# Attention stage of a graph network: groups of 512 edges handled two at a time

**Profile.** How to read it: one execution, slowest core, us unless ns; L and a number is a source line. 1 busy time by engine, 2 the same in 40 slices (tenths; PEclk the granted TensorE clock), 3 DMA queues, 4 the chain that set the end, 5 groups by cost and what they waited for, 6 DMA issues and landing times.

```text
span 8162.8 us, 109596 instructions
## 1 busy us (share of the span) xinstructions
PE 6204.3 (76%) x26411; PEld 4486.5 (55%) x26412; DVE 5445.4 (67%) x17043; ACT 998.0 (12%) x3142; POOL 5965.3 (73%) x6318
## 2 busy tenths in 40 slices
PE   6888888888777777777777777777777777777777
PEld 5777777777544444454445444544545454444455
DVE  6888888888666666666666666666666666666666
ACT  3333333333300000000010000000001000000001
POOL 6777777777477777777757777777776777777775
PEclk6555555555666666656666666666666666666656
DMA  6444444444333333333333333333334333333333
GB/s 164 130 130 132 130 130 130 130 130 123 105 112 112 113 110 113 110 113 110 109 118 113 110 113 113 110 113 110 113 102 126 111 113 110 113 113 110 113 110 101
DMA packets 388865, 953.69 MB, mean 117 GB/s; under 512 B 118848, under 2 KB 165872, under 8 KB 388308
## 3 DMA queue, kind: packets, MB, share of 16 engines
q0 software_dynamic: 300288, 820.39, 34.0%
q1 hardware_dynamic: 81956, 127.65, 5.2%
q10 hardware_dynamic: 6356, 3.20, 0.2%
HBM read 919.67 MB, written 31.13 MB: 116 GB/s over the span
## 4 chain that ended last, share of the span: by engine, by line
POOL 65%; issue 23%; PE 4%; DVE 3%; DMA 2%; POOLq 1%; DVEq 1%; ACT 0%; ACTq 0%; SPq 0%
POOL G L736 65%; DMA G<-gat_rows,idx 2%; PE ps L1762 1%; PE ps L1724 1%; POOLq L731 0%; DVE weighted L1256 0%; PE ps L1814 0%; PE ps L1815 0%; PE ps L1867 0%; PE ps L1759 0%; DVEq L1108 0%; PE ps L1751 0%; POOLq L734 0%; ACTq L801 0%; DMA gat_rows<-ring 0%
## 5 line engine op out<-in xcount | busy, mean ns | idle before, releaser
L736 POOL DMA_INDIRECT G<-mp_rows,idx x4692 | 4436.5, 946 | 1567.9 <-issue 1426.3
L1867 PE MATMUL ps<-selw,G 128*128 128x32 f32 x9384 | 1871.2, 370 | 1336.5 <-DVE selw L1536 1336.5
L1867 PEld LDWEIGHTS ps<-selw,G 128*128 128x128 f32 x9384 | 1809.9, 296 | 1459.4 <-issue 1439.6
L1855 PE MATMUL ps<-weighted,ring 128*128 128x512 f32 x2346 | 2130.6, 1063 | 8.3 <-DVE weighted L1474 8.3
L1509 DVE TENSOR_TENSOR pen<-ps,G 128x1024 f32<-128x1024 f32 x588 | 718.5, 1222 | 2057.9 <-issue 1664.4
L736 POOL DMA_INDIRECT G<-gat_rows,idx x1564 | 1487.8, 951 | 493.0 <-issue 455.7
L1855 PEld LDWEIGHTS ps<-weighted,ring 128*128 128x128 f32 x2346 | 706.5, 331 | 609.4 <-issue 599.7
L949 ACT ACTIVATE gate<-logit,params 128x8 f32<-128x8 f32 x588 | 177.0, 301 | 5635.4 <-DVE logit L1524 5635.3
L1762 PE MATMUL ps<-sel,weighted 128*128 128x32 f32 x3128 | 748.8, 404 | 0.0
L1474 DVE TENSOR_TENSOR weighted<-ps,dhc 128x1024 f32<-128x1024 f32 x588 | 712.3, 1211 | 48.0 <-PE ps L1844 45.7
L1515 DVE SCALAR_TENSOR_TENSOR pen<-pen,ps 128x1024 f32<-128x1024 f32 x588 | 716.6, 1219 | 3.4 <-issue 3.1
(11 more groups left out here) (203 smaller groups left out, 5763.8 us busy)
## 6 DMA issues: line engine op xcount, KB each, us to landing
G<-mp_rows,idx POOLq DMA_INDIRECT x4692
ring<-rel_dst SPq DMA_DIRECT2D x98, 512.0 KB
ring<-rel_dst_tiles SPq DMA_DIRECT2D x288, 128.0 KB
G<-gat_rows,idx POOLq DMA_INDIRECT x1564
mp_rows<-acc SPq DMA_DIRECT2D x36, 512.0 KB, 2.9
gat_rows<-ring SPq DMA_DIRECT2D x16, 384.0 KB, 5.1
ring<-in_x SPq DMA_DIRECT2D x48, 64.0 KB, 1.7
out<-ring SPq DMA_DIRECT2D x12, 256.0 KB, 2.3
```

The lines of the kernel that those rows point to most:

```text
L736: pool.indirect_dma_start(out=Grows[:, u, t, :], out_offset=None, in_=table, in_offset=bass.IndirectOffsetOnAxis(ap=columns(stage, off)[:, ...
L1855: i = mm(PP[off // 2 % 2][:, GE * j:GE * j + GE], ownT[:, off % U + j, :], spread[:, b + j, :], start=True, stop=True)
L1867: i = mm(PS[4 + off // 2 % 2][:, W * j:W * j + W], Grows[:, off % U + j, t, 0:D], selw[:, b + j, W * t:W * t + W], start=(t == 0), stop=(t ...
```

**Starting point.**

| | us |
|---|---|
| median of 3 runs | 8164.21 |
| lowest, highest | 8163.22, 8165.97 |
| the profiled execution | 8164.56 |
| its span | 8162.8 |
| TensorE, VectorE, GpSimd, ScalarE busy (whole span) | 6204.3, 5445.4, 5965.3, 998.0 |

**Computes.**

```python
xh = (x @ W).reshape(-1, H, C)                      # H = 4 heads, C = 32
xi = xh[dst]
xj = xh[src]
alpha = (xi * a_i).sum(-1) + (xj * a_j).sum(-1)
alpha = jax.nn.leaky_relu(alpha, SLOPE)
amax = jax.ops.segment_max(alpha, dst, num_segments=N)
ex = jnp.exp(alpha - amax[dst])
denom = jax.ops.segment_sum(ex, dst, num_segments=N)
alpha = ex / (denom[dst] + 1e-16)
msg = xj * alpha[..., None]
out = jax.ops.segment_sum(msg, dst, num_segments=N)
```

**Patch.** VectorE's and ScalarE's operations of the attention stage work on two groups at once (`n` is 2, and 1 for an odd last group), the semaphores move by two, and each engine's list goes in steps of two groups. Not paired are mx, mxs, the reduction e8s and the updates of running maximum and accumulator. TensorE's matmuls are the same in number and size, in another order. On VectorE the interleaving by `gat_order` is replaced by a list written out. The number of row buffers (8) stays. The message-passing layers are not touched.

```diff
             def gat_pen(k0, off, done=gat):
 
+                n, b = count(k0, off, done), off % 4
                 if reached(k0, off, 2, done):
-                    act.wait_ge(done["mx"], k0 + (off - 1))
-                act.wait_ge(done["selT"], k0 + (off + 1))
-                nc.scalar.activation(pen[:, off % 2, :], selT16[:, off % 4, :], ACT.Identity, bias=negbig[:, 0:1],
-                                     scale=BIG).then_inc(done["pen"], 1)
+                    act.wait_ge(done["mx"], k0 + off)
+                act.wait_ge(done["selT"], k0 + (off + n))
+                nc.scalar.activation(pen[:, 0:n, :], selT16[:, b:b + n, :], ACT.Identity, bias=negbig[:, 0:1],
+                                     scale=BIG).then_inc(done["pen"], n)
 
...
             def gat_selT(k0, off, done=gat):
+                n, b = count(k0, off, done), off % 4
                 if reached(k0, off, 4, done):
-                    dve.wait_ge(done["e8"], k0 + (off - 3))
-                    dve.wait_ge(done["pen"], k0 + (off - 3))
-                dve.wait_ge(*done["offsets"](0, k0, off))
-                make_selT(k0, off, selT16, P, pF[:, 1:2], done["selT"])
+                    dve.wait_ge(done["e8"], k0 + (off - 2))
+                    dve.wait_ge(done["pen"], k0 + (off - 2))
+                if b == 0:
+                    dve.wait_ge(*done["offsets"](0, k0, off))
+                v.tensor_scalar(selT16[:, b:b + n, :], relbc16[:, off % U:off % U + n, :], pF[:, 1:2], None,
+                                ALU.is_equal).then_inc(done["selT"], n)
 
             def gat_sel(k0, off, done=gat):
+                n, u = count(k0, off, done), off % U
                 if reached(k0, off, U, done):
-                    dve.wait_ge(done["nd"], k0 + (off - U + 1))
-                make_sel(k0, off, done["sel"])
+                    dve.wait_ge(done["nd"], k0 + (off - U + 2))
+                rel8 = rel_all[:, bass.ds(k0 * T + off * T, n * T)].unsqueeze(2).to_broadcast([P, n * T, W])
+                v.tensor_tensor(sel[:, u:u + n, :].rearrange("p j (t n) -> p (j t) n", t=T),
+                                iotaF[:, 0:W].unsqueeze(1).to_broadcast([P, n * T, W]), rel8,
+                                ALU.is_equal).then_inc(done["sel"], n)
 
 
...
+            def tops(k0, off, done):
+
+                n, b = count(k0, off, done), off % 4
+                return n, mx[:, b:b + n, 1:2], sm[:, b:b + n, :, :], sm16[:, b:b + n, :, :]
+
             def gat_ma(k0, off, done=gat):
-                m = mx[:, off % 4, :]
-                dve.wait_ge(done["mxs"], 2 * k0 + (2 * off + 2))
-                v.scalar_tensor_tensor(sm[:, off % 4, 0, 1:2], m[:, 1:2], SLOPE, m[:, 1:2], ALU.mult,
-                                       ALU.max).then_inc(done["ma"], 1)
-
+                n, m, parts, parts16 = tops(k0, off, done)
+                dve.wait_ge(done["mxs"], 2 * k0 + (2 * off + 2 * n))
+                v.scalar_tensor_tensor(parts[:, :, 0, 1:2], m, SLOPE, m, ALU.mult, ALU.max).then_inc(done["ma"], n)
 
...
             def gat_rhs(k0, off, done=gat):
 
+                n, m, parts, parts16 = tops(k0, off, done)
                 if reached(k0, off, 2, done):
-                    dve.wait_ge(done["e8"], k0 + (off - 1))
-                dve.wait_ge(done["r2"], k0 + (off + 1))
-                m = sm[:, off % 4, :, :]
-                v.tensor_tensor(rhs16[:, off % 2, :, :].rearrange("p s (a h) -> p s a h", h=H),
-                                dh[:, :].unsqueeze(1).unsqueeze(1).to_broadcast([P, S, 2, H]),
-                                m.unsqueeze(3).to_broadcast([P, S, 2, H]), ALU.mult).then_inc(done["rhs"], 1)
-                v.tensor_tensor(dg[:, off % 2, :, :], dn[:, :].unsqueeze(1).to_broadcast([P, S, W]),
-                                m[:, :, 1:2].to_broadcast([P, S, W]), ALU.mult).then_inc(done["dg"], 1)
+                    dve.wait_ge(done["e8"], k0 + off)
+                dve.wait_ge(done["r2"], k0 + (off + n))
+                each = parts.rearrange("p j s a -> p (j s) a")
+                v.tensor_tensor(rhs16[:, 0:n, :, :].rearrange("p j s (a h) -> p (j s) a h", h=H),
+                                dh[:, :].unsqueeze(1).unsqueeze(1).to_broadcast([P, n * S, 2, H]),
+                                each.unsqueeze(3).to_broadcast([P, n * S, 2, H]), ALU.mult).then_inc(done["rhs"], n)
+                v.tensor_tensor(dg[:, 0:n, :, :].rearrange("p j s w -> p (j s) w"),
+                                dn[:, :].unsqueeze(1).to_broadcast([P, n * S, W]),
+                                each[:, :, 1:2].to_broadcast([P, n * S, W]), ALU.mult).then_inc(done["dg"], n)
 
 
...
             def gat_R(k0, off, done=gat):
 
-                dve.wait_ge(done["ex"], k0 + (off + 1))
+                n, u = count(k0, off, done), off % U
+                dve.wait_ge(done["ex"], k0 + (off + n))
                 if reached(k0, off, 2, done):
-                    dve.wait_ge(done["nd"], k0 + (off - 1))
-                v.tensor_tensor(R[:, off % 2, :].rearrange("p (t c) -> p t c", t=T), Grows[:, off % U, :, 0:D],
-                                PS[6 + off % 2][:, :].rearrange("p (t c) -> p t c", t=T), ALU.mult).then_inc(done["R"], 1)
+                    dve.wait_ge(done["nd"], k0 + off)
+                v.tensor_tensor(R[:, 0:n, :].rearrange("p j (t c) -> p (j t) c", t=T),
+                                Gtiles[:, T * u:T * u + n * T, 0:D],
+                                PP[3][:, 0:n * GE].rearrange("p (t c) -> p t c", c=D), ALU.mult).then_inc(done["R"], n)
 
 
             def gat_tt(k0, off, done=gat):
...
-            gat_order = ((1, gat_mx), (2, gat_e8s), (2, gat_mnew), (5, gat_tt), (1, gat_mxs), (2, gat_al0), (0,
-                gat_selT),
-                         (1, gat_ma), (2, gat_dd), (2, gat_al1), (1, gat_hi), (2, gat_mkeep), (2, gat_al2), (1, gat_r1),
-                         (0, gat_sel), (2, gat_al3), (1, gat_mid), (5, gat_acc), (1, gat_r2), (3, gat_R), (1, gat_rhs))
-
             def gat_step(k0, off, stop=U):
-                for lag, stage in gat_order:
-                    if reached(k0, off, lag) and off - lag < stop:
-                        stage(k0, off - lag)
+                new, last, older = off < stop, reached(k0, off, 2) and off - 2 < stop, reached(k0, off, 4) and off - 4 < stop
+                p, q = off - 2, off - 4
+                second = last and p + 1 < stop
+                if second:
+                    gat_mx(k0, p + 1)
+                if last:
+                    gat_mxs(k0, p)
+                if second:
+                    gat_mxs(k0, p + 1)
+                if new:
+                    gat_selT(k0, off)
+                if last:
+                    gat_ma(k0, p)
+                if older:
+                    gat_R(k0, q)
+                if last:
+                    gat_hi(k0, p)
+                if new:
+                    gat_sel(k0, off)
+                if last:
+                    gat_r1(k0, p)
+                    gat_mid(k0, p)
+                    gat_r2(k0, p)
+                    gat_rhs(k0, p)
+                if new:
+                    gat_mx(k0, off)
+                if last:
+                    gat_e8s(k0, p)
+                    gat_mnew(k0, p)
+                    gat_al0(k0, p)
+                    gat_dd(k0, p)
+                    gat_al1(k0, p)
+                    gat_mkeep(k0, p)
+                    gat_al2(k0, p)
+                if second:
+                    gat_mnew(k0, p + 1)
+                if last:
+                    gat_al3(k0, p)
+                if second:
+                    gat_dd(k0, p + 1)
+                    gat_mkeep(k0, p + 1)
+                if older:
+                    gat_tt(k0, q)
+                    gat_acc(k0, q)
+                    if q + 1 < stop:
+                        gat_tt(k0, q + 1)
+                        gat_acc(k0, q + 1)
 
...
             def gat_e8(k0, off, done=gat):
 
-                b = off % 2
+                n, b = count(k0, off, done), off % 4
                 if reached(k0, off, 2, done):
-                    pe.wait_ge(done["mkept"], k0 + (off - 1))
-                    pe.wait_ge(done["e8s"], k0 + (off - 1))
-                pe.wait_ge(done["selT"], k0 + (off + 1))
-                pe.wait_ge(done["rhs"], k0 + (off + 1))
-                for t in range(T):
-                    mm(PS[2 + b][:, S * 2 * H * t:S * 2 * H * t + S * 2 * H], selT16[:, off % 4, P * t:P * t + P],
-                       rhs16[:, b, :, :].rearrange("p s c -> p (s c)"), start=True, stop=True)
-                pe.wait_ge(done["dg"], k0 + (off + 1))
-                for s in range(S):
-                    i = mm(PS[2 + b][:, P:P + W], headrep[:, :], dg[:, b, s, :], start=(s == 0), stop=(s == S - 1))
-                i.then_inc(done["e8"], 1)
+                    pe.wait_ge(done["mkept"], k0 + off)
+                    pe.wait_ge(done["e8s"], k0 + off)
+                pe.wait_ge(done["selT"], k0 + (off + n))
```

(187 more changed lines are left out.)

36 lines of the change are left out of this document (11 added, 25 removed).

**Predicted.** GpSimd's gathers (10.0 us per two groups) set the pace before; a closed VectorE-TensorE loop of 11.3 us would now exceed them. Over 195 pairs that adds 250 us to 8,164; weighing a clock rise a little gave 8,390 us, range 8,190 to 8,480.

**Outcome.** Run time went up by 5.0%.

| | before | after |
|---|---|---|
| median, us | 8164.47 (8 runs) | 8569.79 (8 runs) |
| lowest, highest | 8163.22, 8165.97 | 8567.28, 8570.66 |
| ratio, 95% interval | | 1.0496 [1.0485, 1.0508] |
| profiled execution's span | 8162.8 | 8568.3 |
| one turn of VectorE's attention loop (8 groups, from one backward branch to the next), mean | 40.19 | 48.79 |

The change costs 405 us. The loop makes 47 turns, and 47 * (48.79 - 40.19) = 404 us: all of it is there.

The account below looks back on a forecast made before the run.

Parts of the forecast that it names:

- The gathers set the pace: Attention stage: GpSimd's 1564 gathers, 10.0 us per two groups, bound it; savings on VectorE or ScalarE cannot shorten it.
- A closed loop through VectorE's maximum and split and TensorE's scores and node sums: Attention stage, new order: VectorE 4.6 us with hand-overs plus TensorE 6.7 us make 11.3 us per pair, 1.3 over the gathers.
- The odd transpose is on the loop's path: TensorE transposes the odd group's rows last in its step, so VectorE's maximum waits for it: 1.09 us per pair.
- The sum, 195 pairs times 1.3 us, +250 us: Attention stage: the loop's 1.3 us excess over the gathers, paid on each of 195 pairs, adds 250 us.
- The clock might rise: Attention stage: TensorE's idling lifts its clock from 0.50, loop under 10 us, time stays 8,164 us; chance of the same 0.12.

**Why the prediction was wrong in its size.**

The prediction said slower, 8,390 us with a range of 8,190 to 8,480; measured 8,569.8 us. The main cause of the measured outcome is the new order of the work, with the pairing a small part of it: the order closes a loop of waits between VectorE and TensorE that takes 11.0 us per pair of groups where the gathers need 10.0, and it can't hide what VectorE loses at the head of each turn of its loop (branch, instruction fetch, register loads). With VectorE's split of the maxima moved ahead of the accumulator updates, the odd transposes early on TensorE and VectorE's loop shifted by 64 small copies ahead of it, all operations still paired, the kernel took 8,188.1 us. No run has the new order with unpaired operations.

- **The gathers set the pace, so nothing saved on VectorE or ScalarE shortens the stage.** Right. VectorE's busy time in the stage fell from 81% to 64%, and neither this kernel nor a variant of it came out under the time of before.
- **A closed loop through VectorE's maximum and split and TensorE's scores and node sums, about 11.3 us per pair against 10.0.** Right in its kind, and slightly too large: 11.0 us in the trace, of it 4.1 us on VectorE from the odd maximum to the end of `rhs` (4.4 in the prediction) and 5.1 us on TensorE from the scores to the end of the node sums (6.2). Moving the odd maximum (0.7 us) out of it as well, ahead of the accumulator updates, gave 150 us (8,378.3 us, against 8,528.0 with the odd transposes early alone), and three of the four pairs of a turn then ran at 9.8 to 10.0 us.
- **The odd transpose is on the loop's path (1.09 us).** Wrong. Put ahead of the score matmuls, it left the order of waits as it was (8,528.0 us, and those 42 us went with a granted clock of 0.53 instead of 0.51). In its place stand the accumulator updates, which VectorE does between the node sums and the odd maximum: 1012.43 to 1013.79 in the timeline of the changed kernel, some 1.4 us. That the sum came out near is luck: the two have like lengths.
- **The sum, 195 pairs times 1.3 us, +250 us.** This is the step that failed: it had no term for the head of a turn. VectorE's backward branch was followed by 3.3 us of nothing where it had been 0.3; with 64 copies ahead of the loop, and the loop the same, the gap and 142 us went away (8,427.3 us). In that kernel three pairs of a turn took 10.9 to 11.0 us and the one across the head 12.7, so the branch and the register loads cost another 1.76 us per turn. The kernel before stood still there too (up to 1.7 us), but could hide it. Added up over 47 turns, with 40.19 us for a turn of before: 47 * (4 * 10.97 - 40.19) = 173 us for the loop, 47 * 1.76 = 83 for the head and 142 for the gap, 398 of the 405 us. The loop alone is less than the 250 forecast, and 225 us lie at the head, for which nothing had been put down.
- **The clock might rise, and the forecast was lowered to 8,390 for it.** It didn't in the changed kernel (0.50 to 0.52 in the stage). It did rise in part in variants that moved TensorE's waits: 0.53 with the odd transposes early, 0.54 to 0.56 with the split early as well. So the way exists, but it was no reason to lower this forecast.

What the gap is: it comes when the same 300 instructions lie elsewhere in the program, in company with five instruction packets per turn, and not with the length of the loop, as the 351 instructions of before ran without it, and got it (4.25 us) when 176 copies were put ahead of them. The Trainium skill, "Runtime: NRT & Kernel Launch", section "Instruction fetch mechanics", says that most engines hold two blocks of instructions, of 256 each, and that a taken branch to a target outside them waits until a DMA has brought it. By that rule a loop of 300 instructions fits or doesn't, depending on where in a block it begins. The runs agree with it: the same 300 instructions came with 168 instruction packets in 1,600 us and the gap, and shifted, with 3 packets and no gap. Where the blocks begin in these programs was not seen, so it is argued and not shown that this rule is the cause.

The gap by itself is not the cause either: in the order of before it cost nothing at all (8,163.7 us against 8,164.6, with 4.25 us of gap on each turn). It counts because the paired orders have no slack at the head, and opening the loop alone doesn't give them any: with the transposes and the split early but without the copies the kernel took 8,375.8 us, as GpSimd waited 4.4 us per turn for the row weighting that stands right behind the head.

**What to carry to other kernels.**

Where an engine off the critical path gets fewer, larger operations, write down the circle of waits that the new order makes and compare it with the pace of the engine that sets the time; here the kernel with everything paired came within 23 us of the one before, and the order, with the head that it couldn't hide, cost 5%. Add to that circle what happens once per turn of the loop (branch, register loads, instruction fetch): the interleaved order hid 5 us of it, the paired ones paid all. When a tuned loop gets slower at its head without a reason in its body, read the gap behind its branch and the instruction packets, and try a few dozen small instructions ahead of it; here 64 took the gap away from one loop and 176 brought it into another.

**What was not expected of the hardware.**

- Adding 64 one-element copies to a program made it 142 us faster, and 188 us in the kernel with the transposes and the split early.
- Dependent small operations on VectorE start 0.26 to 0.30 us apart, at 0.17 us each. In the interleaved order of before the starts of neighbouring small operations are mostly 0.07 to 0.14 us apart. So VectorE was less busy after the change (64% of the stage, 81% before), and yet, where the transposes and the split stood early and it waited for almost nothing, its list took 9.2 us per pair.
- TensorE's granted clock changed with where in the turn it waits: with the same matmuls and only the odd transposes moved, the node sums of two groups took 3.62 us at 0.50 in most pairs and 2.63 us at 0.71 in one of them, and less than 3.3 us in 26 of 133, where the changed kernel had none in 130.
